# Self-edges of a graph layer sorted apart and applied to plainly loaded rows

## The diff under test

Edges whose `src` and `dst` are equal get a bucket of their own, the 50th. Their row within the tile has 128 added, which marks them in the table. Room for 52 chunks of them lies behind the others. At the head of layer 0 their weights are summed per node by small matmuls into `diag_w`, one column per tile. In each layer SyncE loads the rows of a tile plainly, and TensorE multiplies them by the identity scaled with that column, as the last term of the tile's sum. A tile has 16 gathered chunks, the ring 16 buffers, the overflow list 38. The second form counts the marked edges of all chunks one chunk at a time. Buffers and sizes that follow from 50 buckets are left out below.

```diff
+BUCKETS = TILES + 1
+SELF = TILES
...
-U = 17
-STAGES = ((0, 4), (4, 4), (8, 4), (12, 5))
+U = 16
+STAGES = ((0, 4), (4, 4), (8, 4), (12, 4))
...
-OVER = 40
+OVER = 38
+DIAG = 52
+DB = 4
+BATCHES = DIAG // DB
+BATCH_AT = [3 + b * (OVER - 4) // BATCHES for b in range(BATCHES)]
...
-LATE_ROUNDS = -(-((MAX_UNITS + TILES * (CHUNK_UNITS - 1)) // CHUNK_UNITS) // U)
+LATE_ROUNDS = -(-((MAX_UNITS + BUCKETS * (CHUNK_UNITS - 1)) // CHUNK_UNITS) // U)
+PART_AT = (3, 7, 10, 14)
+DIAG_SEL_AT = 4
...
+        diag_rows = xin[2:4]
+        diag_loc = [xin[2 + h][:].rearrange("p (c m) -> p c m", c=DB) for h in range(2)]
+        diag_tile_hot = work[:, U * P:U * P + DIAG * TILES].rearrange("p (c t) -> p c t", c=DIAG)
+        diag_tile_i = sb("diag_tile_i", [P, DIAG], I32)
+        diag_tile = sb("diag_tile", [P, DIAG], F32)
+        diag_w = sb("diag_w", [P, TILES], F32)
+        diag_sel = [sb(f"diag_sel{h}", [P, P], F32) for h in range(2)]
         stats = sb("stats", [P, 4, 6], F32)
...
+            def load_diag(ly, t, j):
+                if not isinstance(t, int) or t >= 2:
+                    wait_alone(sp, ly.tile_summed, t - 1)
+                sp.dma_start(diag_rows[j][0:rows_of(t), :], tile_rows(hidden_dram[ly.n], t, rows_of(t)))\
+                    .then_inc(ly.diag_loaded[j], 16)
...
+                load_diag(ly, 0, 0)
+                load_diag(ly, 1, 1)
                 with sp.Fori(0, BODIES - 1) as it:
                     for j in range(2):
+                        load_diag(ly, it * 2 + (j + 2), j)
                         store(it * 2 + j, j)
                         load(it * 2 + (j + 2), j, it + 1)
+                load_diag(ly, TILES - 1, 0)
                 store(TILES - 3, 0)
                 load(TILES - 1, 0, BODIES)
...
+            sp.wait_ge(diag_ready, 1)
+            for j in range(4):
+                sp.wait_ge(dense[0].hid_stored[j], 16 * ((TILES - j - 1) // 4 + 1))
...
-                mm(bank[7][0:TILES, b:b + 1], col_count[:, b, 0:TILES], ones16[:], start=True, stop=True)\
+                mm(bank[7][0:BUCKETS, b:b + 1], col_count[:, b, 0:BUCKETS], ones16[:], start=True, stop=True)\
                     .then_inc(tile_counts, 1)
...
-            mm(total_over, ones32[:].to_broadcast([TILES, TILES]), over_f[:], start=True, stop=True)\
+            mm(total_over, over_weight[:].to_broadcast([BUCKETS, BUCKETS]), over_f[:], start=True, stop=True)\
                 .then_inc(over_total, 1)
             pe.wait_ge(chunks_ready, 1)
...
+            def sum_diag(ly, t, k, uses, first):
+                n = rows_of(t)
+                pe.wait_ge(ly.diag_sel_ready, t + 1)
+                pe.wait_ge(ly.diag_loaded[k], uses * 16 + 16)
+                for q in range(KB):
+                    done = mm(bank[k][:, q * P:(q + 1) * P], diag_rows[k][0:n, q * P:(q + 1) * P],
+                              diag_sel[k][0:n, :], start=first, stop=(first or q == KB - 1))
+                done.then_inc(ly.tile_summed, 1)
+            def count_diag(loc, tile_hot, first, last):
+                return mm(bank[3][:, 0:TILES], loc, tile_hot, start=first, stop=last)
+            def diag_batch(b):
+                pe.wait_ge(diag_loc_ready, b + 1)
+                for i in range(DB):
+                    c = b * DB + i
+                    done = count_diag(diag_loc[b % 2][:, i, :], diag_tile_hot[:, c, :], c == 0, c == DIAG - 1)
+                done.then_inc(diag_counted, 1)
...
+                        if ly is layer[0] and c in BATCH_AT:
+                            diag_batch(BATCH_AT.index(c))
...
-                            sum_chunk(ly, bank[k], j, i == 0, i == SLOTS - 1)
+                            sum_chunk(ly, bank[k], j, i == 0, False)
                             if i in PART_AT and (not isinstance(t, int) or t >= 1):
                                 product_part(ly, t - 1, 1 - k, PART_AT.index(i))
+                        sum_diag(ly, t, k, it, False)
...
+            v.tensor_tensor(edge_self[:], edge_src[:], edge_dst[:], ALU.is_equal).then_inc(prep, 1)
...
-            v.tensor_copy(edge_tile, edge_loc[:]).then_inc(prep, 1)
-            v.tensor_copy(edge_pack, edge_dst[:]).then_inc(prep, 1)
-            dve.wait_ge(prep, 5)
+            dve.wait_ge(prep, 4)
+            v.scalar_tensor_tensor(out=edge_tile, in0=edge_self[:], scalar=float(SELF), in1=edge_loc[:],
+                                   op0=ALU.mult, op1=ALU.max).then_inc(prep, 1)
+            v.scalar_tensor_tensor(out=edge_pack, in0=edge_self[:], scalar=float(1 << 20), in1=edge_dst[:],
+                                   op0=ALU.mult, op1=ALU.add).then_inc(prep, 1)
...
-                v.tensor_scalar(row_index[:, s], pack_i, 7, None, ALU.logical_shift_right).then_inc(table_ready[half], 1)
-                v.tensor_scalar(loc_i, pack_i, P - 1, None, ALU.bitwise_and).then_inc(table_steps, 1)
-                dve.wait_ge(table_steps, 2 * half + 2)
+                dve.wait_ge(table_steps, 3 * half + 1)
+                v.tensor_scalar(row_index[:, s], pack_i, 7, (1 << 13) - 1, ALU.logical_shift_right,
+                                ALU.bitwise_and).then_inc(table_ready[half], 1)
+                v.tensor_scalar(loc_i, pack_i, 13, P, ALU.logical_shift_right, ALU.bitwise_and)\
+                    .then_inc(table_steps, 1)
+                dve.wait_ge(table_steps, 3 * half + 2)
+                v.scalar_tensor_tensor(out=loc_i, in0=pack_i, scalar=P - 1, in1=loc_i,
+                                       op0=ALU.bitwise_and, op1=ALU.bitwise_or).then_inc(table_steps, 1)
+                dve.wait_ge(table_steps, 3 * half + 3)
                 v.tensor_copy(local_row[:, s], loc_i).then_inc(table_ready[half], 1)
             for half in range(2):
...
-            def aggregate(ly, t, k, with_sum):
+            def aggregate(ly, t, k):
                 if not isinstance(t, int) or t >= 2:
                     dve.wait_ge(ly.product, t - 1)
-                if with_sum:
-                    wait_alone(dve, ly.summed, t * SLOTS + (OVER + SLOTS))
-                    v.tensor_tensor(aggt[k][:], bank[k][:], tile_acc(t, P), ALU.add).then_inc(ly.aggt_ready, 1)
-                else:
-                    v.tensor_copy(aggt[k][:], tile_acc(t, P)).then_inc(ly.aggt_ready, 1)
+                dve.wait_ge(ly.tile_summed, t + 1)
+                v.tensor_tensor(aggt[k][:], bank[k][:], tile_acc(t, P), ALU.add).then_inc(ly.aggt_ready, 1)
+            def select_diag(ly, t, k):
+                if not isinstance(t, int) or t >= 2:
+                    dve.wait_ge(ly.tile_summed, t - 1)
+                v.tensor_scalar(diag_sel[k][:], ident[:], diag_w[:, bass.ds(t, 1)], None, ALU.mult)\
+                    .then_inc(ly.diag_sel_ready, 1)
+            def take_diag():
+                v.tensor_copy(diag_w[:], bank[3][:, 0:TILES]).then_inc(diag_ready, 1)
+                dve.wait_ge(diag_ready, 1)
+            def diag_tiles():
+                cols = slice(CHUNKS, CHUNKS + DIAG)
+                dve.wait_ge(dense[0].hid_ready, TILES)
+                v.tensor_scalar(diag_tile_i[:], row_index[:, cols], 7, None, ALU.logical_shift_right)\
+                    .then_inc(diag_steps, 1)
+                dve.wait_ge(diag_steps, 1)
+                v.tensor_copy(diag_tile[:], diag_tile_i[:]).then_inc(diag_steps, 1)
+                dve.wait_ge(diag_steps, 2)
+                v.tensor_tensor(diag_tile_hot, bcast(diag_tile[:], 2, TILES), bcast(iota[:, 0:TILES], 1, DIAG),
+                                ALU.is_equal).then_inc(diag_steps, 1)
+                dve.wait_ge(diag_steps, 3)
+                v.tensor_tensor(diag_tile_hot, diag_tile_hot, bcast(weight[:, cols], 2, TILES), ALU.mult)\
+                    .then_inc(diag_steps, 1)
+                dve.wait_ge(diag_steps, 4)
+            def diag_batch(b):
+                if b >= 2:
+                    dve.wait_ge(diag_counted, b - 1)
+                at = CHUNKS + b * DB
+                v.tensor_tensor(diag_loc[b % 2], bcast(local_row[:, at:at + DB], 2, P), bcast(iota_self[:], 1, DB),
+                                ALU.is_equal).then_inc(diag_loc_ready, 1)
...
-                        where = places_of(first, 10)
-                        for i in range(10):
+                        n = min(10, OVER - first)
+                        where = places_of(first, n)
+                        for i in range(n):
                             c = first + i
+                            if ly is layer[0] and c == 0:
+                                diag_tiles()
+                            if ly is layer[0] and c + 2 in BATCH_AT:
+                                diag_batch(BATCH_AT.index(c + 2))
                             add(ly, c, c % 4, where[i])
                             select(ly, c + U, c % U)
+                    if ly is layer[0]:
+                        dve.wait_ge(diag_counted, BATCHES)
+                        take_diag()
                     dve.wait_ge(ly.added, OVER)
...
```

(145 more changed lines are left out.)

61 lines of the change are left out of this document (32 added, 29 removed).

## The program it belongs to

```python
loop = arange(6250)
src, dst = concat([s, d, loop]), concat([d, s, loop])       # then both sorted by dst
h = maximum(layernorm(x), 0)
x = x + segment_sum(h[dst] * edge_weight[:, None], src) @ W0.T
h = maximum(layernorm(x), 0)
x = x + relu(segment_sum((h @ W1)[dst] * edge_weight[:, None], src))
```

## Baseline

| what | value |
|---|---|
| median of three runs | 2734.07 us |
| the profiled execution | 2728.11 us, span 2726.0 us |
| TensorE busy | 2401.7 us (88%) |
| GpSimd busy | 1930.7 us (71%) |
| VectorE busy | 1271.3 us (47%) |
| ScalarE busy | 421.0 us (15%) |
| gathers in both layers | 1746 |
| chain that ended last | GpSimd 31%, issue 25%, TensorE 19%, DMA 12%, VectorE 11% |

### Its profile

One profiled execution on the slowest core, in us unless ns is written; L12 is line 12 of the kernel. 1 busy time (PEld: TensorE's weight loads), 2 busy tenths in 40 slices (PEclk: granted clock), 3 DMA queues, 4 the chain that ended last, 5 costly groups with the idle time before them and its releaser, 6 DMA issues.

```text
span 2726.0 us, 54263 instructions
## 1 busy us (share of the span) xinstructions
PE 2401.7 (88%) x17845; PEld 2090.1 (77%) x17845; DVE 1271.3 (47%) x2903; ACT 421.0 (15%) x1553; POOL 1930.7 (71%) x2009
## 2 busy tenths in 40 slices
PE   4698997589999999999999968999999999999997
PEld 1488886588788887887888857878877788877886
DVE  7799997543343433334334335333333333333332
ACT  1367665001111111111111110000000000000000
POOL 1067777677777777777777757777777777777775
PEclk8589888799999999999999989999999999999999
DMA  4322321677877778777777767777777777777776
GB/s 130 129 77 84 93 69 39 156 218 245 251 244 244 246 247 251 244 243 248 246 250 244 244 183 212 229 237 234 232 232 235 238 233 233 232 236 237 232 233 189
DMA packets 212150, 565.55 MB, mean 207 GB/s; under 512 B 41935, under 2 KB 55204, under 8 KB 212098
## 3 DMA queue, kind: packets, MB, share of 16 engines
q0 software_dynamic: 146752, 458.73, 57.0%
q1 hardware_dynamic: 54194, 95.47, 10.1%
q10 hardware_dynamic: 11152, 10.66, 1.2%
HBM read 500.61 MB, written 53.45 MB: 203 GB/s over the span
## 4 chain that ended last, share of the span: by engine, by line
POOL 31%; issue 25%; PE 19%; DMA 12%; DVE 11%; ACT 1%; DVEq 0%; POOLq 0%; ACTq 0%; SPq 0%
POOL row_ring L556 30%; PE bank L728 14%; DMA row_ring<-hidden,staged_index 10%; PE bank L746 3%; PE bank L685 2%; DVE acc L843 2%; POOL sorted_units L542 1%; DVE work L982 1%; DVE work L976 1%; DVE stats L821 1%; DVE row_ring L952 1%; DVE work L979 1%; DMA row_ring<-in_edge_weight 1%; DVE acc L1034 1%; ACT work L1217 0%
## 5 line engine op out<-in xcount | busy, mean ns | idle before, releaser
L556 POOL DMA_INDIRECT row_ring<-hidden,staged_index x1746 | 1654.1, 947 | 563.3 <-issue 511.2
L728 PEld LDWEIGHTS bank<-work,row_ring 128*128 128x128 f32 x13968 | 1671.4, 193 | 452.9 <-issue 290.7
L728 PE MATMUL bank<-work,row_ring 128*128 128x128 f32 x13968 | 1745.0, 279 | 190.9 <-DMA row_ring<-hidden,staged_index 150.7
L1026 DVE TENSOR_SCALAR work<-iota,local_row,weight 128x128 f32<-128x128 f32 x1746 | 644.3, 374 | 1259.5 <-PE bank L728 1254.5
L746 PE MATMUL bank<-wt,hid 128*128 128x512 f32 (+1 forms) x784 | 406.1, 601 | 1.7 <-DVE hid L1049 1.7
L542 POOL DMA_INDIRECT sorted_units<-row_ring,dest_now x221 | 265.0, 1199 | 192.0 <-ACT dest_now L1207 126.5
L1256 ACT COPY staged_index<-row_index 128x4 int32 (+3 forms) x412 | 78.5, 192 | 1353.2 <-PE bank L728 1352.7
L685 PE MATMUL bank<-work 125*128 125x104 f32 x1700 | 234.5, 299 | 30.7 <-ACT work L1217 17.6
L685 PEld LDWEIGHTS bank<-work 125*128 125x128 f32 x1700 | 221.4, 212 | 33.1 <-DVE work L982 18.5
L1217 ACT ACTIVATE work<-work,row_ring 125x52 f32<-125x52 f32 x850 | 203.7, 324 | 85.1 <-DVE work L976 85.1
L979 DVE TENSOR_TENSOR work<-iota,row_ring 125x1280 f32<-125x1280 f32 x85 | 126.0, 1483 | 0.0
(11 more groups left out here) (118 smaller groups left out, 472.5 us busy)
## 6 DMA issues: line engine op xcount, KB each, us to landing
row_ring<-hidden,staged_index POOLq DMA_INDIRECT x1746, 3.7
xin<-in_x SPq DMA_DIRECT2D x96, 256.0 KB, 3.6
hidden<-hid SPq DMA_DIRECT2D x96, 256.0 KB, 3.7
x<-xin SPq DMA_DIRECT2D x48, 256.0 KB, 3.7
xin<-x SPq DMA_DIRECT2D x48, 256.0 KB, 4.4
out<-xin SPq DMA_DIRECT2D x48, 256.0 KB, 3.4
acc<-zeros ACTq DMA_DIRECT2D x17, 612.5 KB
sorted_units<-row_ring,dest_now POOLq DMA_INDIRECT x221
```

Of the source, the lines that this page charges most:

```text
L556: g.indirect_dma_start(rows[j][:], None, hidden_dram[ly.n], bass.IndirectOffsetOnAxis(ap=staged_index[:, j:j + 1], axis=0))\
L728: done = mm(at[:, q * P:(q + 1) * P], rows[j][:, q * P:(q + 1) * P], sel[:, j, :], start=(first and (last or q == 0)), stop=(last and (fir ...
L1026: v.tensor_scalar(sel[:, j, :], iota[:], local_row[:, bass.ds(c, 1)], weight[:, bass.ds(c, 1)], ALU.is_equal, ALU.mult).then_inc(ly.sel_re ...
```

## Measured

The edit saved 4.4% of the run time.

The changed kernel takes 2615.99 us (median of four runs, 2612.89 to 2617.81) against 2736.02 us for the kernel before (four runs, 2726.83 to 2741.17): ratio 0.9564, interval 0.9536 to 0.9592, so 120 us less. The profiled executions have spans of 2726.0 us before and 2615.7 us after, 110.3 us apart.

What follows compares the result with a forecast made beforehand. GpSimd's gather issue was taken as the bound, before and, just, after the change: 2734 - 127.5 (gathers) + 5 (head of layer 0) + 5 (sort and ends) = 2617 us, range 2600 to 2642.

Steps and rivals of the forecast that it cites:

- The cause of the gain: Gather loops of both layers: GpSimd issues one gather per 1.25 us; 102 fewer save 102 x 1.25 = 127.5 us.
- That TensorE stays just under GpSimd: Each tile, both layers: TensorE still needs about 19.05 us against 16 x 1.25 = 20.0 us of gathers.
- TensorE's need per tile: Gather loops: 17 chunks at 0.93 us and 4 product parts at about 0.81 us make 19.05 us.
- the expectation for the tripled product: Self-edge product done three times: TensorE needs 20.91 us a tile, about 88 us over the change, near 2704 us.
- The head of layer 0: Start of layer 0: extra VectorE passes put it about 7 us behind the gathers, partly hidden; 5 us in the sum.
- The sort and the ends: Sort with 50 buckets, extra passes over edges and table, additional matmuls at both ends: about 5 us more.
- The late form: Tiles overflow 16 chunks by more than the 38 listed; VectorE adds all chunks: over 4000 us; slower overall 0.06.

## Afterwards

### Why the prediction was right, and where its steps were not

**The cause of the gain.** For each chunk of 128 edges GpSimd issues one gather, busy 0.95 us with 0.30 us between two, and that 1.25 us sets the pace of both layers. The change issues 102 fewer. From first to last gather the two layers together take 2183.6 us before and 2061.3 after, 122.2 us less, where the forecast had 102 x 1.25 = 127.5. With 17 gathers per tile put back and the self-edges still apart, the kernel took 2748.1 us against 2616.0, and 2730.3 for the kernel before measured beside it: the whole gain goes with the gathers. Forecast were 2617 us, measured 2616.0.

**That TensorE stays just under GpSimd.** The forecast had TensorE need less time per tile than the 20.0 us that 16 gathers take. This held, though TensorE is the largest share (33%) of the chain that ended last. With three quarters of the self-edge product left out the kernel took 2618.5 us, with the product doubled 2617.1, and 400 gathers went out in 500 us of layer 1 each time. With it tripled TensorE was busy all the time and the kernel took 2651.6 us. The share of the chain says where the links happened to run, not what more or less work on that engine is worth.

**TensorE's need per tile was mis-sized.** The forecast had 19.05 us, from 0.93 us for the matmuls of a chunk and 0.81 us for a product part (a quarter of the product of the tile before with the layer's weights; four of them in a tile). Read from start to start, the lines of the kernel before that it was taken from give 0.92 and 0.86 us, and the same trace has chunks of 0.89 us a little earlier. Where TensorE never idles, a chunk is 0.89 us and a part 0.86, which makes 17 x 0.89 + 4 x 0.86 = 18.6 us. The slack to 20.0 was 1.4 us a tile and not 0.95. This moved nothing in the sum, but the expectation for the tripled product, reckoned from it, came out too high by 52 us.

**The head of layer 0: size near, way wrong.** The forecast had VectorE fall about 7 us behind there, with extra passes over the self-edges' table, partly hidden by the ring of buffers, and put 5 us into the sum. VectorE's lag cost nothing: in layer 0 no gather after the first was preceded by more than 0.31 us of idle time. Measured are 4.6 us, and they come from GpSimd. Two passes with both inputs in SBUF (2.81 us each) held gathers up to 3.09 and 2.54 us, and a comparison of 128x512 held a third up to 1.38 us: (3.09 + 2.54 + 1.38) - 3 x 0.95 = 4.2 us. Five more, of 1.01 to 1.39 us, add 0.9. Only gathers that began while such an instruction ran were held. With fills in place of the two passes the gathers beside them took 0.95 us again, and layer 0's gathers 3.7 us less in the one execution measured. The Trainium skill, SBUF — State Buffer, "Who interferes with whom", says that a VectorE instruction with two SBUF inputs contends with a GpSimd instruction that reads SBUF, for a read interface that they share. The trace agrees as far as it goes: the gather reads its indices from SBUF, each held one ended 0.81 to 0.83 us after VectorE's instruction, and one that began beside an addition of the same size with one input in PSUM took 0.94 us. That it is the read interface on which they meet, no run here shows.

**The sort and the ends: too small.** The forecast had about 5 us for the sort with 50 buckets and the additional matmuls at both ends. The profiled pair shows 11.9: 9.9 up to the first gather, 1.0 between the layers and 1.0 after the last gather. The self-edge product of a tile (8 matmuls, 0.9 us) stands at both ends, but that it costs the 1.0 us there isn't shown: with three quarters of it left out the two ends took 26.8 and 21.8 us, longer than the 24.9 and 20.7 of the change. The sort ended 9.3 us later in the profiled pair. Of that 3.3 us were there when the matmuls that rank the edges began (108.50 and 111.77 us). The rest can't be put down to the change: with the same sort of 50 buckets, five further executions ended it between 492.0 and 500.0 us, against 488.9 before. TensorE's granted clock between 160 and 450 us was 0.90 before, 0.87 in the change and 0.86 in the one that ended it last, and 0.91 in the one that ended it first; but 0.93 went with 492.5 us and 0.91 also with 496.0, so the clock alone doesn't order them. What the 50th bucket costs in the sort is between 3 and 11 us by these executions, set against the single profiled one of the kernel before.

**The late form did not run.** The strongest way to the other side was that the chunks beyond 16 per tile don't fit the list of 38 and a second form runs in which every chunk is treated as overflow, over 4000 us. The profile shows 76 overflow adds, 38 in each layer, and 1644 gathers, as the usual form has.

**The total is partly luck.** The forecast's terms make 117.5 us less (127.5 - 5 - 5). The two profiled spans are 110.3 us apart: the gathers give 122.2, held ones included, where the forecast had 122.5, and the rest takes 11.9 where it had 5. The medians are 120.0 us apart, and the runs before spread over 14 us. That the forecast time came within 1.0 us of the measured one is therefore partly luck.

### What to carry to other kernels

Where one engine issues transfers without a pause, count transfers: each one saved is worth its cadence (here 1.25 us), until the next engine is full. Rows that lie in order can be fetched by another queue; here that slowed neither the gathers (400 in 500 us as before) nor TensorE (it never waited ahead of the product with these rows). Measure the next engine's need from a stretch where it never idles, and test it by adding work to it, not by its share of the chain. Keep wide VectorE passes with two SBUF inputs away from the time in which GpSimd issues gathers.

### What the runs showed of the hardware

An indirect gather of 128 rows is busy 0.95 us. In the change one that began while a VectorE instruction with two inputs in SBUF was running ended 0.81 to 0.83 us after that instruction, up to 3.09 us long; one that was under way when the instruction began wasn't held (nor, with 17 gathers per tile, one that began 0.03 us after it). A fill of the same 128x2548 tensor (2.18 us) held none up. Additions of 128x512 with one input in PSUM didn't either (0.94 us beside one), nor `select`, 128x128 with one tensor input, which ran beside gathers all along. The first gather of layer 0 took 1.15 us (1.04 before); it isn't among the eight, and what held it wasn't followed up. Two fp32 matmuls of 128x128 by 128 columns (one column part) take 0.22 us in a row at granted clock 1.00 (32 in 3.57 us).
